# A new order of steps, loads of X set by set, and one power for the roots of the degrees

**Profiler page.** How to read it: one execution, slowest core, us unless ns; L and a number is a source line. 1 busy time by engine, 2 the same in 40 slices (tenths; PEclk the granted TensorE clock), 3 DMA queues, 4 the chain that set the end, 5 groups by cost and what they waited for, 6 DMA issues and landing times.

```text
span 512.2 us, 5893 instructions
## 1 busy us (share of the span) xinstructions
PE 350.2 (68%) x2069; PEld 183.3 (36%) x2069; DVE 217.5 (42%) x587; ACT 206.7 (40%) x265; POOL 146.0 (28%) x212
## 2 busy tenths in 40 slices
PE   5866463565695995998800001996967689999994
PEld 3521111011121221222200000221954679999994
DVE  6544322357655464353100340484324332566533
ACT  2343332434665895796800200589302012222211
POOL 1414133214736777004000088000003110333111
PEclk7875566657877897797955555597558565999998
DMA  8201010101110231311111000000000000000101
GB/s 304 110 8 54 1 31 5 34 1 31 44 50 15 75 80 32 74 27 25 25 26 26 14 0 0 0 2 1 1 3 1 1 1 0 22 22 22 42 22 42
DMA packets 23588, 16.31 MB, mean 32 GB/s; under 512 B 19686, under 2 KB 21174, under 8 KB 23558
## 3 DMA queue, kind: packets, MB, share of 16 engines
q1 hardware_dynamic: 20486, 9.48, 6.8%
q0 software_dynamic: 2928, 6.00, 4.4%
q10 hardware_dynamic: 144, 0.43, 0.3%
HBM read 11.80 MB, written 2.10 MB: 27 GB/s over the span
## 4 chain that ended last, share of the span: by engine, by line
PE 30%; issue 22%; POOL 22%; SPq 15%; ACT 5%; DVE 4%; DMA 2%; POOLq 0%; DVEq 0%; ACTq 0%
PE Z L595 19%; SPq L382 14%; POOL V L1407 11%; PE PM L595 9%; POOL sqr L1437 4%; PE Z L826 2%; ACT t L445 1%; POOL D L337 1%; ACT h L449 1%; DMA V<-in_vx 1%; POOL PT L1469 1%; POOL r L356 1%; ACT y L455 1%; ACT PR L485 1%; DMA V<-in_vx,idx 1%
## 5 line engine op out<-in xcount | busy, mean ns | idle before, releaser
L1178 DVE SCALAR_TENSOR_TENSOR PR<-y,PR 128x128 f32<-128x128 f32 (+5 forms) x83 | 52.1, 628 | 94.0 <-ACT y L455 92.2
L455 ACT ACTIVATE y<-Z 128x1024 f32<-128x1024 f32 x44 | 46.5, 1056 | 69.2 <-DVEq L1182 37.2
L595 PE MATMUL Z<-e,cw 64*64 64x512 f32 x352 | 64.7, 813 | 5.3 <-ACT t L445 5.3
L1407 POOL DMA_INDIRECT V<-in_vx,idx x61 | 59.5, 975 | 27.7 <-issue 16.4
L439 ACT ACTIVATE e<-Z 128x1024 f32<-128x1024 f32 x44 | 45.9, 1044 | 53.1 <-PE Z L595 53.1
L445 ACT ACTIVATE t<-Z 128x1024 f32<-128x1024 f32 x44 | 46.3, 1051 | 50.3 <-PE Z L595 50.3
L595 PE MATMUL Z<-h,cw 64*64 64x512 f32 x352 | 60.9, 770 | 0.0
L595 PE MATMUL Z<-PT,cq 99*128 99x512 bf16 x88 | 33.4, 469 | 23.0 <-DVE PT L949 20.8
L449 ACT ACTIVATE h<-t 128x1024 f32<-128x1024 f32 x44 | 47.9, 1088 | 0.1
L595 PE MATMUL Z<-wu,h 128*128 128x128 f32 x196 | 41.7, 317 | 8.5 <-ACT h L527 3.5
L595 PE MATMUL PTPf<-cw,sqr 128*128 128x64 f32 x2 | 0.7, 448 | 63.9 <-POOL sqr L1437 63.9
(11 more groups left out here) (189 smaller groups left out, 514.0 us busy)
## 6 DMA issues: line engine op xcount, KB each, us to landing
LT<-in_at SPq DMA_DIRECT2D x8, 512.0 KB, 7.5
X<-V SPq DMA_DIRECT2D x122, 16.0 KB
out_y<-X SPq DMA_DIRECT2D x7, 256.0 KB, 2.6
V<-in_vx,idx POOLq DMA_INDIRECT x61, 2.6
cw<-in_c_w ACTq DMA_DIRECT2D x1, 417.5 KB, 3.2
cl<-in_c_l SPq DMA_DIRECT2D x1, 416.0 KB, 4.4
cq<-in_c_q SPq DMA_DIRECT2D x1, 288.0 KB, 4.4
out_y<-X SPq DMA_DIRECT2D x2, 128.0 KB, 2.0
```

The lines of the kernel that those rows point to most:

```text
L455: nc.scalar.activation(y[:, k, :], Z2[:, :], ACT.Exp).then_inc(S["s_y"], 1)
L595: return nc.tensor.matmul(o, w, r, start=start, stop=stop)
L1178: ins = V_.scalar_tensor_tensor(dst, src, 1.0, dst, ALU.add, ALU.mult)
L1407: G.indirect_dma_start(V[:, a, :], None, vx_r, bass.IndirectOffsetOnAxis(ap=idx[:, a - FIX:a - FIX + 1], axis=0))\
```

**Old kernel.**

- median of 3 runs: 508.11 us (506.53 to 511.17)
- the profiled execution's own time: 514.42 us
- its span: 512.2 us
- TensorE matmul busy: 350.2 us, 68%
- VectorE, ScalarE, GpSimd busy: 217.5, 206.7, 146.0 us
- mean granted TensorE clock: 0.727
- chain that ended last, by engine: PE 30%, issue 22%, POOL 22%, SPq 15%, ACT 5%, DVE 4%

**Reference program.**

```python
def layer0(x, distances):                       # distances = adj, (64, 128, 128)
    e_k = jnp.exp(-10.0 * (distances[..., None] - centers) ** 2)      # 150 centers
    h = ssp(jnp.einsum('bijk,kf->bijf', e_k, W1) + b1)               # softplus - log 2
    w_l = ssp(jnp.einsum('bijf,fg->bijg', h, W2) + b2)
    return jnp.sum(x[:, :, None, :] * w_l, axis=2)

def layer1(inputs, graph):
    deg = jnp.sum(graph, axis=-1)
    d = deg ** (-0.5)
    L = eye - d[:, :, None] * graph * d[:, None, :]
    # Chebyshev polynomials T0..T3 of L, times inputs, times weight, summed
    return out + bias

x = layernorm(x + layer0(x, adj))
x = layernorm(x + layer1(x, adj))
```

**Change tried.** The units at which sorting rounds, turning and copying of blocks, and choosing of rows stand are moved; block 4 is split by VectorE instead of GpSimd; GpSimd gathers rows in other portions. The loads of X are issued set by set behind the wait for each set's rows, not behind the waits for all. The first half of the fixed rows stays on SyncE's queue, the second goes to ScalarE's. The two powers over 64 partitions become one over 128, and VectorE spreads its result. The transposition of the roots moves from unit 37 to behind the last unit. Small setup steps change places, and two tiny matmuls write to other banks.

```diff
-TURN_BEGIN = {5: 3, 7: 4, 10: 5, 13: 6, 17: 7, 25: 8, 33: 9}
-EVAC_STEP = {1: 2, 4: 3, 6: 4, 9: 5, 12: 6, 16: 7, 24: 8, 32: 9}
+TURN_BEGIN = {5: 3, 7: 4, 10: 5, 14: 6, 18: 7, 26: 8, 34: 9}
+EVAC_STEP = {1: 2, 3: 3, 5: 4, 8: 5, 12: 6, 16: 7, 24: 8, 32: 9}
...
-ROUND_STEPS = {3: range(3, 4), 4: range(4, 6), 5: range(6, 8), 6: range(8, 10), 7: range(10, 14), 8: range(15, 22),
-               9: range(22, 30)}
+ROUND_STEPS = {3: range(1, 2), 4: range(3, 5), 5: range(5, 7), 6: range(7, 11), 7: range(10, 15), 8: range(15, 22),
+               9: range(22, 29)}
...
 # SyncE
+            sp.dma_start(X[0:2 * FIX, :, :], vx[:, 0:2 * FIX, N:W].rearrange("b i c -> i b c")).then_inc(S["s_x"], 16)
             for n in range(1, len(SETS)):
-                sp.wait_ge(s_row[n], 16 * SETS[n][1])
+                first, size = SETS[n]
+                sp.wait_ge(s_row[n], 16 * size)
+                for a in range(first, first + size):
+                    for i2 in range(2):
+                        sp.dma_start(X[2 * a + i2:2 * a + i2 + 1, :, :], V[64 * i2:64 * i2 + 64, a, N:W])\
+                            .then_inc(S["s_x"], 16)
             sp.dma_start(cl[:, :], c_l).then_inc(S["s_wl"], 16)
-            sp.dma_start(X[0:2 * FIX, :, :], vx[:, 0:2 * FIX, N:W].rearrange("b i c -> i b c")).then_inc(S["s_x"], 16)
-            for a in range(FIX, TILES):
-                for i2 in range(2):
-                    sp.dma_start(X[2 * a + i2:2 * a + i2 + 1, :, :], V[64 * i2:64 * i2 + 64, a, N:W])\
-                        .then_inc(S["s_x"], 16)
...
 # TensorE
-                if q == 4:
+                if q == 5:
                     select_rows(1)
-                if q == 9:
+                if q == 11:
                     select_rows(2)
-                if q == 13:
+                if q == 15:
                     select_rows(3)
-                if q == 15:
+                if q == 17:
                     transpose_rows()
-                if q == 37:
-                    transpose_roots()
...
                 for bk in following:
                     transpose_block(bk)
+                    if bk == 1:
+                        select_rows(0)
...
             layer2(UNITS - 2)
             layer2(UNITS - 1)
-            row_degrees(UNITS - DEG0 - 4, B).then_inc(S["s_deg"], 1)
+            transpose_roots()
+            row_degrees(DEGS, B).then_inc(S["s_deg"], 1)
...
 # VectorE
-                if q == 0:
-                    rank(2)
-                if q == 1:
-                    for r in range(3, 6):
+                if q == 2:
+                    for r in range(2, 6):
                         rank(r)
                     name_rows(1)
                 if q == 3:
                     row_indices(1)
-                if 6 <= q < 8:
-                    rank(2 * q - 6)
-                    rank(2 * q - 5)
-                if q == 7:
-                    name_rows(2)
-                if q == 8:
-                    row_indices(2)
-                if 9 <= q < 12:
+                if q == 5:
+                    split(4)
+                if 7 <= q < 9:
                     rank(2 * q - 8)
                     rank(2 * q - 7)
-                if q == 11:
+                if q == 8:
+                    name_rows(2)
+                if q == 9:
+                    row_indices(2)
+                if 10 <= q < 13:
+                    rank(2 * q - 10)
+                    rank(2 * q - 9)
+                if q == 12:
                     name_rows(3)
-                if q == 12:
+                if q == 13:
                     row_indices(3)
...
-                if q == UNITS - 10:
+                if q == UNITS - 13:
                     ranked_roots()
-                if q == UNITS - 6:
-                    roots_by_graph()
+                if q == UNITS - 3:
+                    spread_roots()
...
 # GpSimd
             gather_rows(3, 11)
             block(3)
-            gather_rows(11, 15)
-            block(4)
-            gather_rows(15, 20)
+            gather_rows(11, 21)
             block(5)
-            gather_rows(20, 24)
+            gather_rows(21, 27)
             block(6)
-            gather_rows(24, 36)
+            gather_rows(27, 39)
             block(7)
-            gather_rows(36, 60)
+            gather_rows(39, 60)
             block(8)
             gather_rows(60, TILES)
             block(9)
             pool.wait_ge(S["s_degr"], 1)
-            for i2 in range(2):
-                k = slice(64 * i2, 64 * i2 + 64)
-                G.tensor_tensor(sqr[k, i2::2], degr[k, :], phalf[k, :], ALU.pow).then_inc(S["s_sqr"], 1)
+            G.tensor_tensor(sqd[:, :], degr[:, :], phalf[:, :], ALU.pow).then_inc(S["s_sqd"], 1)
```

More of the change, by code:

```diff
@@ L129 @@
 GR = 8
-DEG0 = 14
+DEG0 = 18
 DEGS = UNITS - DEG0
@@ L231, in build @@
         degr = sb("degr", [128, TILES])
+        sqd = sb("sqd", [128, TILES])
         sqr = sb("sqr", [128, N])
@@ L314, in build @@
         names = """s_blank s_ones s_mem s_pt0 s_cg s_w s_cst s_wabs s_diag s_setA s_setP s_rowA s_rowP
-                   s_mask s_kt s_keyr s_krn s_rk s_sel s_idx s_rt s_xid s_x s_perm s_degr s_sqr s_sqt s_sq
+                   s_mask s_kt s_keyr s_krn s_rk s_sel s_idx s_rt s_xid s_x s_perm s_degr s_sqd s_sqr s_sqt s_sq
                    s_arg s_e s_z1 s_t s_h s_z2 s_y s_p s_run s_mx s_gath s_split s_parts s_ptt s_pt s_deg s_d s_di
@@ L367, in _ @@
         def _(sp):
-            for i2 in range(2):
-                sp.dma_start(V[64 * i2:64 * i2 + 64, 0:FIX, 0:N], vx[:, i2:2 * FIX:2, 0:N]).then_inc(s_row[0], 16)
+            sp.dma_start(V[0:64, 0:FIX, 0:N], vx[:, 0:2 * FIX:2, 0:N]).then_inc(s_row[0], 16)
             sp.dma_start(cq[:, :], c_q).then_inc(S["s_cst"], 16)
@@ L406, in _ @@
         def _(act):
+            act.dma_start(V[64:128, 0:FIX, 0:N], vx[:, 1:2 * FIX:2, 0:N]).then_inc(s_row[0], 16)
             act.dma_start(cw[:, :], c_w).then_inc(S["s_w"], 16)
@@ L423, in _ @@
             nc.scalar.activation(h0, t0, ACT.Ln, bias=1.0).then_inc(S["s_setA"], 1)
-            act.wait_ge(S["s_setP"], 3)
-            copy(zb, Z0[:, 512:513]).then_inc(S["s_setA"], 1)
             act.wait_ge(S["s_rowP"], 2)
             copy(b2rows[32:33, :], ROWS2[32:33, :]).then_inc(S["s_rowA"], 1)
-            act.wait_ge(S["s_setP"], 4)
+            act.wait_ge(S["s_setP"], 3)
             nc.scalar.activation(tq, Z1[:, 1:2], ACT.Exp, bias=b2p[:, :]).then_inc(S["s_setA"], 1)
-            act.wait_ge(S["s_setA"], 6)
+            act.wait_ge(S["s_setA"], 5)
             nc.scalar.activation(phi0, tq, ACT.Ln, bias=1.0).then_inc(S["s_setA"], 1)
@@ L433, in _ @@
             copy(b2rows[64:65, :], ROWS2[64:65, :]).then_inc(S["s_rowA"], 1)
+            act.wait_ge(S["s_setP"], 4)
+            copy(zb, Z0[:, 512:513]).then_inc(S["s_setA"], 1)
             act.wait_ge(S["s_setP"], 5)
@@ L659, in transpose_roots @@
             def transpose_roots():
-                pe.wait_ge(S["s_sqr"], 2)
+                pe.wait_ge(S["s_sqr"], 1)
                 pe.wait_ge(S["s_pt"], NBLK)
@@ L719, in _ @@
             setup_layer1()
-            setup_bound()
             setup_rows(1)
             setup_layer2()
-            setup_rows(2)
-            setup_counts()
-            keep_awake(4)
             pe.wait_ge(S["s_cst"], 16)
             transpose_block(0)
+            setup_rows(2)
+            setup_bound()
+            setup_counts()
+            pe.wait_ge(S["s_pt0"], 1)
+            pe.wait_ge(S["s_setA"], 7)
+            args(0, first=True)
             zero_counts(0)
             zero_counts(1)
-            pe.wait_ge(S["s_pt0"], 1)
-            pe.wait_ge(S["s_setA"], 5)
-            args(0, first=True)
             for q in range(UNITS):
@@ L739, in _ @@
                     args(q + 1)
-                if q == 4:
+                if q == 5:
                     select_rows(1)
-                if q == 9:
+                if q == 11:
                     select_rows(2)
-                if q == 13:
+                if q == 15:
                     select_rows(3)
-                if q == 15:
+                if q == 17:
                     transpose_rows()
-                if q == 37:
-                    transpose_roots()
                 if q == 0:
                     pe.wait_ge(S["s_setA"], 8)
-                    zero_counts(2)
-                    zero_counts(3)
                 layer1(q)
                 if q == 0:
-                    zero_counts(4)
-                    zero_counts(5)
+                    for c in range(2, 5):
+                        zero_counts(c)
                 if q == 1:
-                    zero_counts(6)
-                    zero_counts(7)
+                    for c in range(5, 8):
+                        zero_counts(c)
                 if q == 2:
                     pe.wait_ge(S["s_rowA"], 3)
-                    select_rows(0)
                 if q >= 2:
@@ L767, in _ @@
                     transpose_block(bk)
+                    if bk == 1:
```

(46 more changed lines are left out.)

**Predicted.** Three quarters through, the kernel was taken to be bound by a queue, SyncE's 122 small loads of X, not arithmetic. Terms: 508 - 61 - 4 - 25 = 418 us, range 392 to 440.

**After the run.** New time over old: 0.7701, so faster.

The changed kernel takes 393.22 us in the median of four runs (389.03 to 394.12), beside 509.64 us for the kernel before in the same set of runs: a ratio of 0.7701, 95% interval 0.7627 to 0.7776, or 116.4 us less. That lies at the low edge of the predicted range (392 to 440), 25 us under the predicted 418.

The account below looks back on a forecast made before the run.

Parts of the forecast that it names:

- The gap of 65 us: From 255 to 320 us ScalarE has three instructions; 61 of these 65 us go, 4 more since the clock need not recover.
- X is there before the first permutation: Before the permutations: with rows last landing at 207 us, only the last set's 16 loads remain, about 11 us.
- Of some 55 us lost before 157 us I count 25 as recovered: Earlier in the loop, units wait for blocks of sorted rows; the reordered steps recover 25 of some 55 us.
- Sorting moves one to three steps ahead: In the loop before 157 us: sorting rounds move one to three steps ahead, part of the 25 us recovered.
- The later choices of rows: On TensorE, the second, third and fourth choice of rows move one or two steps back, set against the earlier gain.
- The last 132 us stay: At the kernel's end: the last 132 us remain unchanged.
- The strongest way to end slower: Later choices of rows delay gathers by the gap's gain, X late again, loop ending about 515 us; slower 0.01.

**Why the prediction was right in direction and range, and 25 us too high.**

The main cause of the measured outcome is the queue of 122 small loads of X, the nodes' features, which SyncE sent only when the last row had landed and which held the permutations, and with them VectorE, ScalarE and TensorE. With the loads sent set by set, the one power and the transposition of the roots behind the loop, and without the new order of steps, the kernel took 443.71 us instead of 509.04: 65.3 us of the 116. The other 50.5 us are the new order of steps, setup included. The measured 393.22 us lie only just inside the range, whose lower end is 392.

- *The gap of 65 us (about 255 to 320 us, where the loop stood) goes, 61 of it and 4 more for the clock behind it.* It held as a whole: 65.3 us alone, and 104.2 against 39.1 us between unit 37 and the end of the loop. How it splits into 61 and 4 no run shows. The early loads alone gave 39 us, since the two powers then still held TensorE for 22.7 us and the units behind the gap ran eight matmuls in 1.99 instead of 1.09 us; the single power and the moved transposition together gave the other 26.
- *X is there before the first permutation.* It held: the permutations' wait for X of 43.3 us is gone, and the last load starts at 176.2 us, the first permutation at 194.3.
- *"Of some 55 us lost before 157 us I count 25 as recovered."* This is the step that failed: the term of 25 us measured 50.5 with the other parts in place. From the kernel with early loads and one power but the old order to the changed kernel, unit 4 comes 7.6 us earlier, units 4 to 17 take 36.5 us less (109.6 to 73.1) and units 17 to 37 7.1 us less (94.8 to 87.7). Inside units 4 to 17 the time without a matmul falls by 25.8 us, the size I had given to the whole; 10.7 us are the same matmuls at a clock of 0.78 instead of 0.67, which I had not counted, nor the start, nor what is won behind 157 us. That clock is hardly a gain by itself: with idle matmuls (of zeros, ahead of TensorE's waits) raising it to 0.76 on the old order, the kernel gained only 4 us, though the zeros may have taken up to 4 us of TensorE's time themselves.
- *Sorting moves one to three steps ahead.* The diff has one or two: block 3's rounds start two steps earlier, those of blocks 4 to 6 one, and those of blocks 6 and 7 end one step later.
- *The later choices of rows are set against the gain, as a cost.* The waits point the other way. TensorE had stood 9.4 us for the ranks with the choices early, and stands 1.7 us now. With the second choice, the sorting and copying of block 3 and the splitting of block 4 put back to where they stood, TensorE waited 5.57 us for the ranks, GpSimd 23.5 us for block 3, the next rows came 10 to 20 us later, and the kernel took 402.51 us, 9.3 more; what the choice alone has of this was not tried. With the setup put back the kernel took 398.34 us, about 5 more, with intervals that overlap. These two runs account for some 14 of the 50 us; how the rest divides among the later blocks and choices was not tried, and the account of it below is read from waits.
- *The last 132 us stay.* They did: 135.9 and 136.6 us from the end of the degrees on.
- *The strongest way to end slower* (later choices hold the gathers up, X late again) did not come: the last row is issued at 163.35 us instead of 204.65.

What the order took away is read from the waits of GpSimd (POOL) and TensorE (PE) between 15 and 255 us: who waited for what, total us, times, longest. SRT are sorted values, BUF a block's split parts, PT its copy behind the transposition, RW the ranks for a choice of rows. Before:

```profile
POOL D L337 <- DVE SRT L928: 78.7, 6, 25.6
```

```profile
PE PTPf L711 <- POOL BUF L363: 29.3, 6, 7.9
PE Z L595 <- DVE PT L949: 20.8, 6, 5.2
PE PM L595 <- DVE RW L976: 9.4, 2, 5.0
```

After:

```profile
POOL D L338 <- DVE SRT L928: 37.6, 4, 15.5
```

```profile
PE PTPf L713 <- POOL BUF L364: 17.2, 4, 7.0
...
PE PTPf L713 <- DVE BUF L364: 5.6, 1, 5.6
PE Z L597 <- DVE PT L949: 3.9, 2, 3.0
...
PE PM L597 <- DVE RW L976: 1.7, 1, 1.7
```

I had looked at the blocks' sorting, splitting and gathers alone. With the copies of blocks 3 to 5 one step earlier and the choices one or two units later, another 25 us of TensorE's waits are gone (20.8 and 9.4 us before, 3.9 and 1.7 after). Gathers and splits stand in one program on GpSimd, so a split that waits for sorting also holds every gather written behind it. The Trainium skill, page "TensorE: Matmul & The Clock Gate", section "Architectural detail: the array is 16× 32×32, not 1× 128×128", calls GpSimd's queue a strict FIFO for each of its Q7 cores; the trace agrees: with block 3's sorting put back, row 11 is issued behind that block's split at 63.8 us, 4.4 us after its index was written.

**What to carry to other kernels.**

A long row of small loads that waits for the last of many producers should be split by producer: its issue time then hides under the production. Behind such a gap look for the next thing in series, as the early loads alone freed 39 us, and the single power and the moved transposition behind them another 26. Where engines run fixed programs in order, ask of each wait what stands behind it: a consumer placed too early holds its engine as a producer placed too late does, and moving it back can take such a wait away. Count such shifts along the whole loop, the setup and the clock included, not only in the stretch where the loss is seen.

**What the runs showed of the hardware.**

- One power over 128 partitions by 64 columns took 10.98 us, and one over 64 partitions by 64 columns 11.04 us in the mean: half the partitions cost as much. The Trainium skill, "GPSIMD Engine Reference", section "Architecture", has each of the engine's eight cores own 16 fixed partitions; the equal times fit that.
- A load of 16 KB from SBUF to SBUF kept SyncE's queue 0.6 us (median) and 122 of them about 80 us. The Trainium skill, "DMA: Bandwidth & Descriptors", section "Issuing engines are not separate DMA queues", calls the time to start a DMA "usually small relative to the DMA itself". For one load the trace agrees (the last one took 2.17 us from issue to landing in the kernel before); in this case the sum of such starts set the end: with the new order but the loads late, the permutations waited 54.9 us for X.
- In the stretch of the degrees by row the granted clock is 0.50 on average, the lower of the two levels (1.2 of 2.4 GHz), before and after the change, while TensorE is busy with matmuls of one column for nearly all of it (16.24 of 16.45 us after). Ahead of it, units 37 and on had run at 0.82 after the change.
